# Q and K products of one head each, with two token halves in the two column halves of TensorE

**Trace summary.** One profiled execution on the slowest core, in us unless ns is written; L12 is line 12 of the kernel. 1 busy time (PEld: TensorE's weight loads), 2 busy tenths in 40 slices (PEclk: granted clock), 3 DMA queues, 4 the chain that ended last, 5 costly groups with the idle time before them and its releaser, 6 DMA issues.

```text
span 2020.8 us, 39525 instructions; the slowest of 8 cores (1982.4 to 2020.8 us)
## 1 busy us (share of the span) xinstructions
PE 1898.8 (94%) x13691; PEld 1015.6 (50%) x13691; DVE 1131.7 (56%) x2014; ACT 932.9 (46%) x1712; POOL 487.2 (24%) x547
## 2 busy tenths in 40 slices
PE   6789988799999999899999999899999999999999
PEld 3344443345555545555555555555555555444444
DVE  4477777834465566556444565656656444456530
ACT  5457763323555565444344555566434344234200
POOL 1111111122232223233332333223223331111100
PEclk9899999999999999999999999999999999999999
DMA  6779787786444335236446335344354335768762
GB/s 197 237 245 292 244 267 254 227 277 214 129 144 145 95 90 178 84 126 209 137 120 241 120 111 169 94 126 146 95 181 154 123 116 172 235 224 254 230 219 84
DMA packets 179753, 353.85 MB, mean 175 GB/s; under 512 B 81611, under 2 KB 82275, under 8 KB 179558
## 3 DMA queue, kind: packets, MB, share of 16 engines
q1 hardware_dynamic: 111158, 232.16, 36.5%
q0 software_dynamic: 68400, 119.17, 18.3%
HBM read 389.40 MB, written 91.76 MB: 238 GB/s over the span
## 4 chain that ended last, share of the span: by engine, by line
PE 73%; DVE 11%; issue 7%; ACT 6%; DMA 2%; SPq 1%; another core or an unknown queue 0%; DVEq 0%; ACTq 0%; POOL 0%; POOLq 0%
PE d L648 17%; PE d L649 17%; PE d L650 17%; PE pr L648 5%; PE pr L650 5%; PE pr L649 5%; DVE wu L1150 2%; DVE pc L1235 1%; PE po L648 1%; PE po L650 1%; PE po L649 1%; ACT wu L1394 1%; DVE bns L1158 1%; DMA ew<-xa_rows 1%; DMA ew<-wdense 1%
## 5 line engine op out<-in xcount | busy, mean ns | idle before, releaser
L1150 DVE TENSOR_TENSOR wu<-ew,wu 128x512 bf16<-128x512 f32 x624 | 393.5, 686 | 241.2 <-ACT wu L1394 236.4
L618 POOL DMA_INDIRECT ew<-wexp,widx x312 | 339.4, 1088 | 763.2 <-DVE wu L1150 693.3
L648 PE MATMUL d<-xb,wr 128*128 128x512 bf16 x1024 | 391.0, 382 | 16.5 <-DVE xo L955 10.5
L1394 ACT CAST wu<-ew 128x512 bf16<-128x512 f32 x624 | 344.9, 616 | 132.2 <-PE pr L650 118.3
L649 PE MATMUL d<-xb,wr 128*128 128x512 bf16 x1024 | 390.6, 381 | 0.0
L650 PE MATMUL d<-xb,wr 128*128 128x512 bf16 x1024 | 390.3, 381 | 0.0
L648 PE MATMUL pr<-rt,wu 128*128 128x128 bf16 x1248 | 218.6, 221 | 27.3 <-DVE wu L1150 16.7
L650 PE MATMUL pr<-rt,wu 128*128 128x128 bf16 x1248 | 219.1, 221 | 2.6 <-issue 2.3
L649 PE MATMUL pr<-rt,wu 128*128 128x128 bf16 x1248 | 218.7, 221 | 1.8 <-issue 1.8
L648 PE MATMUL d<-wr,xb 128*128 128x512 bf16 x512 | 195.2, 381 | 7.2 <-ACT xb L1417 2.9
L648 PE MATMUL d<-wr,r 128*128 128x512 bf16 x512 | 196.5, 384 | 0.0
(11 more groups left out here) (214 smaller groups left out, 2629.9 us busy)
## 6 DMA issues: line engine op xcount, KB each, us to landing
wr<-w_hl SPq DMA_DIRECT2D x192, 512.0 KB
ew<-wdense SPq DMA_DIRECT2D x64, 512.0 KB, 6.7
w_hl<-wr POOLq DMA_DIRECT2D x64, 512.0 KB, 7.2
y_d<-rt SPq DMA_DIRECT2D x78, 256.0 KB
ew<-xr_rows SPq DMA_DIRECT2D x20, 512.0 KB, 7.7
ew<-xa_rows SPq DMA_DIRECT2D x16, 512.0 KB, 7.5
xn_rows<-ew POOLq DMA_DIRECT2D x16, 512.0 KB, 6.2
v_tok<-xo SPq DMA_DIRECT2D x32, 256.0 KB
```

What stands on the lines that cost most here:

```text
L618: E.indirect_dma_start(out=(ed if down else eu)[i], out_offset=None, in_=wexp[down][i], in_offset=bass.IndirectOffsetOnAxis(ap=widx[:, q:q ...
L648: E.matmul(o, ah, bh, start=start, stop=False)
L1150: E.tensor_sub(lo, src, hi).then_inc(*v_ul.up(q, u))
L1394: E.copy(hi, src).then_inc(*a_u.up(q, u))
```

**Old kernel.**

| | before |
| --- | --- |
| median of 3 runs | 2009.13 us (2006.35 to 2009.99) |
| the profiled execution: time, span of its slowest core | 2022.38 us, 2020.8 us |
| TensorE matmul busy | 1898.8 us, 94%, 13691 instructions |
| TensorE weight load busy | 1015.6 us, 50% |
| VectorE busy | 1131.7 us, 56% |
| ScalarE busy | 932.9 us, 46% |
| GpSimd busy | 487.2 us, 24% |
| mean granted clock of the eight cores | 0.985 to 0.989 |

**Computes.**

```python
xn = _layernorm(x)                                  # x: 2 x 8192 x 1024
x = x + attn(xn, w_qkv, w_proj, b_proj) + ffn(xn, gate, up, down, shared_up, shared_down)

def attn(x, ...):                                   # H = 16 heads, 64 each
    q, k, v = (x @ w_qkv.T).reshape(b, n, 3, 16, 64)
    a = softmax(einsum('bnhd,bngd->bnhg', q, k) * 64 ** -0.5)
    o = einsum('bnhg,bngd->bnhd', a, v)
    return swapaxes(o, 1, 2).reshape(b, n, 1024) @ w_proj.T + b_proj

def ffn(x, ...):                                    # 8 experts, top 2; one shared expert
    routed = sum over chosen experts of w * (relu(x @ up.T) ** 2) @ down.T
    return routed + relu(x @ shared_up.T) ** 2 @ shared_down.T
```

**Modification.** Each half-step of a Q or K step now makes one head: 64 weight columns by 512 tokens, as two matmuls of 64x256 that write partitions 0 to 63 (first 256 tokens) and 64 to 127 (last 256 tokens) of the same accumulator. All eight `kc` are taken in the half-step, with the same three products. The tile then lies in the accumulator as Q and K are stored, and ScalarE and VectorE take it in one operation of 128x512 each. The steps of the shared expert keep the old form.

```diff
-        def head_of(buf, j, p, u):
-            hd, x = 2 * (j % 8) + p, 2 if j < 8 else 8
-            return buf[64 * u:64 * u + 64, :].rearrange("p (a y) -> p a y", y=16 * x)[
-                :, :, x * hd:x * hd + x]
+        def heads(buf, j):
+            jj, x = j % 8, 2 if j < 8 else 8
+            return buf.rearrange("p (a y) -> p a y", y=16 * x)[
+                :, :, 2 * x * jj:2 * x * jj + 2 * x].rearrange("p a (h x) -> p a h x", h=2)
+
+        def dk_heads(j):
+            return dk[j % 4][:, :].rearrange("p (h a x) -> p a h x", h=2, x=2 if j < 8 else 8)
...
-                    for kc in range(4 * half, 4 * half + 4):
-                        if i < 24:
-                            xh, xl = (x[:, 4096 * p + 512 * kc:4096 * p + 512 * kc + 512]
-                                      for p in range(2))
-                        else:
-                            xh, xl = (x[:, 4096 * p:4096 * p + 4096].rearrange(
-                                "p (t k n) -> p k t n", t=4, k=8)[:, kc] for p in range(2))
+                    for kc in range(8) if i < 24 else ():
+                        r = slice(128 * kc + 64 * half, 128 * kc + 64 * half + 64)
+                        for a, lo, st, sp in ((wh, 0, kc == 0, False), (wh, 4096, False, False),
+                                              (wl, 0, False, kc == 7)):
+                            for u in range(2):
+                                o = lo + 512 * kc + 256 * u
+                                m = E.matmul(d[64 * u:64 * u + 64, 256 * half:256 * half + 256],
+                                             a[:, r], x[:, o:o + 256], start=st, stop=sp)
+                    for kc in range(4 * half, 4 * half + 4) if i >= 24 else ():
+                        xh, xl = (x[:, 4096 * p:4096 * p + 4096].rearrange(
+                            "p (t k n) -> p k t n", t=4, k=8)[:, kc] for p in range(2))
                         m = three(d[:, :], wh[:, 128 * kc:128 * kc + 128],
                                   wl[:, 128 * kc:128 * kc + 128], xh, xl, kc == 0, kc == 7)
...
-                        for p in range(2):
-                            E.wait_ge(*a_qk.at(c, j, p))
-                            for u in range(2):
-                                H, L = (qh, ql) if j < 8 else (kh, kl)
-                                m = E.tensor_tensor(
-                                    head_of(L, j, p, u),
-                                    dk[j % 4][64 * p:64 * p + 64, 256 * u:256 * u + 256]
-                                    .rearrange("p (a x) -> p a x", x=2 if j < 8 else 8),
-                                    head_of(H, j, p, u), ALU.subtract)
-                        m.then_inc(*v_qk.up(c, j))
+                        E.wait_ge(*a_qk.at(c, j))
+                        H, L = (qh, ql) if j < 8 else (kh, kl)
+                        E.tensor_tensor(heads(L, j), dk_heads(j), heads(H, j), ALU.subtract
+                                        ).then_inc(*v_qk.up(c, j))
...
-                    for p in range(2):
-                        for u in range(2):
-                            m = E.copy(head_of(qh if j < 8 else kh, j, p, u),
-                                       dk[j % 4][64 * p:64 * p + 64, 256 * u:256 * u + 256]
-                                       .rearrange("p (a x) -> p a x", x=2 if j < 8 else 8))
-                        m.then_inc(*a_qk.up(c, j, p))
+                    E.copy(heads(qh if j < 8 else kh, j), dk_heads(j)).then_inc(*a_qk.up(c, j))
```

**Predicted.** The prediction took TensorE to bound the kernel in the Q and K stretches. Shape changes (16 us) plus slower pairs (5) minus evacuation gain (3) made it 18 us slower: 2027 us, range 2013 to 2038.

**Outcome.** New time over old: 1.0146, so slower.

| | before | after |
| --- | --- | --- |
| median (lowest to highest) | 2009.56 us (2006.35 to 2277.38) | 2048.68 us (2033.23 to 2116.18) |
| ratio, 95% interval | | 1.0146 (1.0084 to 1.0208) |
| profiled execution, span of its slowest core | 2020.8 us | 2031.7 us |
| matmul busy, instructions | 1898.8 us, 13691 | 1922.6 us, 18299 |
| weight load busy | 1015.6 us | 1195.8 us |

The kernel is slower by 1.46%, 29 us (17 to 42). One of the four executions behind each median ran at a lower clock, and the ratio leaves it out.

A forecast was written before the change was run, and what follows sets the result against it.

The forecast's parts named there:

- TensorE bounds these stretches, and a shorter evacuation gives next to nothing: Four stretches with the Q and K steps: TensorE busy 548.15 of 560.00 us; shorter evacuation gains 3 us.
- The feared other side: Pairs hide their shape changes behind weight loads; lighter VectorE and ScalarE release expert-product waits: 2000 us; faster given 0.09.
- The pairs run side by side, 110 ns for 256 columns: Q and K matmuls: 24 pairs take 2.64 us a half-step against 2.58; 4 to 8 us over 128 half-steps.
- The price of a change of shape, 0.07 and 0.09 us: TensorE going from 128-column work to 64-column pairs and back: 0.07 and 0.09 us, read from attention output products.
- The number of round trips, 100: Q and K half-steps followed by other 128-column work, by the schedule: about 100 round trips, costing 16 us.
- The sum, 18 us: Whole kernel: 16 us for round trips plus 5 for pairs minus 3 of evacuation gain, slower; slower given 0.81.

**Why the prediction was right in its direction and too small in its size.**

What was measured: 1.46% slower, 29 us (17 to 42), where 18 us were forecast and 2038 was the top of the range. The main cause is the one that was named: TensorE pays for every change between full-width matmuls and pairs on its two 64-column halves. On the cores without unexplained idle time the change cost 20.7 us (the median of the die that is ahead went from 1987.0 to 2007.7 us); about 15 of them are 79 round trips at 0.19 us, and about 6 the slower pace of the pairs. The rest of the 29 us, some 8, comes on the slowest core alone; the prediction had no term for it. With full-width matmuls of 256 columns in their place, so without a change of shape, the same median was 1986.7 us; with 128 further round trips put into the middle of the half-steps it was 2032.3 us, 0.19 to 0.22 us each.

- **TensorE bounds these stretches, and a shorter evacuation gives next to nothing: right.** The prediction counted 3 us of gain, too little for the timing to show. With the larger operations alone, 69 us of VectorE's time and 60 us of ScalarE's fell away, and the kernel stayed at 0.9995 (0.9965 to 1.0026). The feared other side, that lighter engines release waits of the expert products, did not come: TensorE's waits for the weight halves on VectorE were 26.6 us on a core of the die ahead before, and 26.2 after.
- **The pairs run side by side, 110 ns for 256 columns: right.** A pair takes 110 ns, and 12 full-width matmuls of 512 columns, 2.59 us, became 24 pairs in about 2.64. Four to eight us were forecast; it is about 6: with the 15 us of round trips these make up the 20 us by which the Q and K intervals grew from one such core to another.
- **The price of a change of shape, 0.07 and 0.09 us: too low.** It is 93 ns on the way in and 99 on the way out, 0.19 for both. It was read from the attention output stage. There 27 ns, the pace of the gate matmuls of 8 columns, was taken off the way in, and 60 ns for the last pair off the way out; from the start of that pair's second matmul the way out is 152 ns, and 128 columns take 53 of them. The Trainium skill's page TensorEngine Tiling (Array Packing), Key Properties, says that changing the tiling mode drains the engine, while changing only the tile does not. The trace agrees: about 0.1 us at each change, and pairs that follow each other 110 ns apart.
- **The number of round trips, 100: too high.** The trace has 79: 20, 28 and 27 in the first three chunks and 4 in the last. The last expert product of the schedule falls on half-step 403, so 28 of the last chunk's Q and K half-steps, from 404 on, follow each other with no other work of TensorE between them. The two errors cancel, which is luck: 100 x 0.16 = 16 us were forecast, 79 x 0.19 = 15 measured.
- **The sum, 18 us, taken as that of the slowest core: the step that failed.** It holds for the die that is ahead, 20.7 us. But the time is that of the slowest core, and in each profile one die is behind, with gaps of mostly up to 1.5 us in TensorE's work that no wait explains. There a larger number of matmuls costs more than its column time. The two kernels that change no shape show it: with full-width matmuls of 256 columns, twice as many as before, the die ahead lost nothing and the timed ratio was 1.0062 (1.0024 to 1.0100), 12 us; with 128 columns, as many as in the change, the die ahead lost 9.7 us and the ratio was 1.0170 (1.0104 to 1.0235), 34 us. On average the measured time stood 23 us above the median of the die ahead with the kernel before, 22 with the larger evacuation alone, 32 and 33 in two kernels with twice the matmuls in the Q and K steps, and 37 to 49 in four with four times as many. The prediction had no term for four times as many matmuls and weight loads, and a range too narrow on that side.

What stays open: how much of the 29 us is this last term. The difference is 29 - 21 = 8 us for the whole change, with an interval from nothing to some 20; with the new matmuls and the old evacuation the ratio was 1.0196, 39 us, and on average 15 of them came on top of the 20 that the die ahead lost. With pairs of 512 columns, half as many, the ratio was 1.0124, 25 us, 8 of them on top; the intervals of these three ratios overlap.

Nor is it known what the gaps are. They lie mostly in one stretch of the program, from about 450 to 1800 us, and their ends stand in no fixed distance to the transfers of the instruction queue (113 of 16 KB before, 149 after). But they come back at the same places of the program. In the three kernels that run 18,299 matmuls on a core (the whole change, its matmuls alone, and full-width ones of 128 columns), nine cores of the dies behind, on different chips, all have a gap within 5 matmuls of numbers 4400, 5344, 6288, 9831, 10775 and 11720, and nine cores of the dies ahead have none within 500 of them. So the gaps go with the place in the program and with the die. What TensorE lacks at these places, no run here shows.

**What to carry to other kernels.**

Two half-width matmuls of 256 columns side by side cost no more than one of the full width (110 and 109 ns here), but each change between the two forms of the array costs TensorE about 0.1 us each way; where such steps alternate with full-width work, count the edges in the schedule, to its end, before the columns, and keep work of one form together. An evacuation that is off the path gives nothing back, however many operations it saves. Where the slowest of several cores sets the time, look at what the cores that are behind do differently, and take a larger number of matmuls as a term of its own, even where their columns are the same.

**What was not expected of the hardware.**

The same program ran on one die with 0.6 us of unexplained idle time on TensorE, and on a core of the other with 30 us (full-width matmuls of 128x128 in the Q and K steps; 3 to 15 us with the kernel before), at a clock of 0.988 and 0.984; which die it was went with the chip, whatever the kernel, and the gaps came back at the same places of the program. A weight load of 64 columns took 111 ns and one of 128 columns 98 to 99, yet at two loads in 109 ns the pairs kept their pace.
